# First keys and values with the contraction outermost, from row tiles of the weights, context loaded ahead of x

**Profile.** The page is one execution under the profiler, slowest core; times in us unless marked ns, Lnnn a source line. Parts: engine busy times, 40 slices in busy tenths (PEclk is TensorE's granted clock), DMA queues, the critical chain, the costliest instruction groups (busy, mean ns, idle before and its releaser), DMA issues.

```text
span 482.4 us, 7389 instructions; the slowest of 8 cores (477.1 to 482.4 us)
## 1 busy us (share of the span) xinstructions
PE 450.6 (93%) x2676; PEld 174.7 (36%) x2676; DVE 392.7 (81%) x428; ACT 288.4 (60%) x396; POOL 209.4 (43%) x213
## 2 busy tenths in 40 slices
...
DMA packets 30307, 32.43 MB, mean 67 GB/s; under 512 B 5424, under 2 KB 21936, under 8 KB 30272
## 3 DMA queue, kind: packets, MB, share of 16 engines
...
...
## 4 chain that ended last, share of the span: by engine, by line
PE 65%; DVE 17%; issue 5%; ACT 4%; DMA 4%; SPq 2%; POOL 2%; DVEq 0%; ACTq 0%; POOLq 0%
PE banks L892 14%; PE banks L893 13%; PE banks L894 13%; PE banks L1027 8%; PE banks L1017 8%; DVE shared L832 7%; DVE maxima L816 6%; PE banks L996 3%; DMA lower_tri<-lower 2%; ACT shared L634 2%; PE banks L1035 2%; PE banks L958 2%; PE banks L1050 2%; SPq L378 2%; DMA x_buf<-x 1%
## 5 line engine op out<-in xcount | busy, mean ns | idle before, releaser
L816 DVE TENSOR_REDUCE maxima<-banks 128x4 f32<-128x2048 f32 x64 | 146.4, 2287 | 19.2 <-PE banks L996 18.5
L634 ACT ACTIVATE shared<-banks 128x1024 f32<-128x1024 f32 x128 | 125.5, 1025 | 39.5 <-PE banks L1017 38.3
L832 DVE TENSOR_TENSOR shared<-shared 128x2048 f32<-128x2048 f32 x48 | 115.6, 2414 | 3.9 <-PE banks L1027 2.3
L1017 PE MATMUL banks<-q_stack,k_stack 97*128 97x512 f16 x256 | 69.4, 381 | 2.9 <-ACT shared L634 0.9
L1027 PE MATMUL banks<-shared,v_buf 128*32 128x512 f32 x512 | 65.6, 603 | 0.3 <-ACT shared L634 0.3
L492 POOL TENSOR_TENSOR o_buf<-den_blocks,o_buf 128x512 f32<-128x512 f32 x16 | 30.2, 1888 | 57.7 <-DVE den_blocks L845 56.3
L496 POOL TENSOR_TENSOR o_lo<-o_buf,o_hi 128x512 f16<-128x512 f32 x16 | 25.0, 1565 | 55.3 <-ACT o_hi L649 55.3
L454 POOL TENSOR_TENSOR ln_tmp<-ln_tmp,minus_half 128x2 f32<-128x2 f32 (+1 forms) x36 | 20.9, 581 | 48.1 <-DVE ln_tmp L718 46.1
L1017 PEld LDWEIGHTS banks<-q_stack,k_stack 97*128 97x128 f16 x256 | 20.3, 97 | 54.7 <-ACT shared L634 25.6
L892 PE MATMUL banks<-ctxT_hi,wk_hi 128*128 128x512 f16 x64 | 25.4, 396 | 14.1 <-DVE ctxT_lo L796 14.0
L996 PE MATMUL banks<-k_buf,q_buf 32*128 32x512 f16 x256 | 26.4, 390 | 6.2 <-DVE maxima L816 5.6
...
## 6 DMA issues: line engine op xcount, KB each, us to landing
...
```

The costliest lines, as they stand in the source:

```text
L634: act.activation(probs(s)[:, 2 * pr:2 * pr + 2, :], banks[:, bank:bank + 2, :], ACT.Exp, scale=EXP_SCALE).then_inc(exp_done.sem, 1)
L816: dve.tensor_reduce(maxima[:, HT * g:HT * g + HT, qt], banks[:, bank:bank + HT, :], AX_X, ALU.max)\
L832: dve.tensor_tensor(probs(TT * g), probs(TT * g), probs(n), ALU.add).then_inc(sum_s.sem, 1)
L1017: last = pe.matmul(banks[:, bank + j, :], k_stack[0:STACK + 1, h, P * kt:P * kt + P], q_stack[0:STACK + 1, h, :], start=True, stop=True)
```

**Starting point.**

| what | before |
|---|---|
| median of the runs | 484.64 us |
| the profiled execution | 484.15 us |
| its span on the slowest core | 482.4 us |
| spans of the 8 cores | 477.1 to 482.4 us |
| TensorE busy | 450.6 us (93%) |
| VectorE busy | 392.7 us (81%) |
| ScalarE busy | 288.4 us (60%) |
| GpSimd busy | 209.4 us (43%) |
| chain that ended last | PE 65%, DVE 17%, issue 5%, ACT 4%, DMA 4% |
| first matmul | 13.99 us |
| maxima of batch 0 (L816) | begin at 28.7, the last at 82.4 us |

**Reference program.**

```python
x = x + _L0_xattn_ref(_layernorm(x), ctx_1024, ctx_1024, Wq, bq, Wk, bk, Wv, bv, Wo, bo)
#   q = LN(x) @ Wq.T + bq;  k = ctx @ Wk.T + bk;  v = ctx @ Wv.T + bv
#   softmax(q k^T / sqrt(32)) v, heads joined, @ Wo.T + bo
x = x + _L0_ffn_ref(_layernorm(x), Wg, bg, W1, W2)
#   logits = x @ Wg.T + bg; softmax over the best 2; gelu(x W1^T) W2^T, scaled by 2 and by the gate
```

**Change tried.** The weights for keys and values are both loaded as four row tiles (128 rows, all 512 columns), each contiguous in memory. In batch 0 the keys and the values are computed with the contraction tile outermost: unit `KT:0.n` (or `VT:0.n`) adds the products of contraction tile n to all four output tiles, which stand in four PSUM banks at once; it needs only row tile n of the weight and tile n of the context. The low parts of both weights are now written by VectorE in one operation from the unscaled weight, where GpSimd wrote most of them from a scaled copy made by ScalarE. The values' half units of later batches wait for half the context only. The context is issued ahead of x, and the orders of all engines and all batches are new; the work in each of the later batches is the same.

```diff
 PE_ORDER = """
-Ka:0.0@1 XT:0.0@4 XT:0.1@5 Ka:0.1@2 XT:0.2@6 XT:0.3@3 Kb:0.0@1 Kb:0.1@2 Qa:0.0@6 Qb:0.0@6 Qa:0.1@4 B:0.0@0
...
+KT:0.0@4 KT:0.1@4 VT:0.0@0 KT:0.2@4 KT:0.3@4 VT:0.1@0 VT:0.2@0 XT:0.0@6 XT:0.1@4 XT:0.2@7 XT:0.3@5 VT:0.3@0
+Qa:0.0@5 Qb:0.0@5 B:0.0@0 Qa:0.1@7 Qb:0.1@7 B:0.1@0 Qa:0.2@4 Qb:0.2@4 B:0.2@0 Ka:1.0@6 Va:1.0@5 B:0.3@0 Vb:1.0@5
...
 SP_ORDER = """
-LK:0.0 LX:0.0 LX:0.1 LX:0.2 LB:0.0 LX:0.3 LC:0.0 LC:0.1 LK:0.1 LC:0.2 LS:0.0 LI:0.0 LQ:0.0 LK:0.2 LC:0.3 LQ:0.1
-LQ:0.2 LQ:0.3 LV:0.0 LX:1.0 LK:0.3 LO:0.0 SKK:0.0 L1:0.0 SKQ:0.0 LC:1.0 LR:0.0 L2:0.0 SKK:0.1 LC:2.0 RD:0.0
...
+LC:0.0 LK:0.0 LC:0.1 LC:0.2 LK:0.1 LK:0.2 LQ:0.0 LB:0.0 LC:0.3 LV:0.0 LX:0.0 LK:0.3 LX:0.1 LI:0.0 LV:0.1 LX:0.2
+LX:0.3 LS:0.0 LQ:0.1 LV:0.2 LV:0.3 LX:1.0 LQ:0.2 LC:1.0 LQ:0.3 SKK:0.0 LO:0.0 L1:0.0 SKK:0.1 L2:0.0 LR:0.0
...
+            def load_rows(w, t):
+                sp.dma_start(stage[w][:, t, :], dram_of[w].rearrange("(t p) d -> p t d", p=P)[:, t, :])\
+                  .then_inc(piece_in[w, t].sem, DMA)
...
+                if kind in ("PKl", "PVl"):
                     w = kind[1].lower()
                     dve.wait_ge(piece_hi[w].sem, n + 1)
+                    dve.scalar_tensor_tensor(out=w_lo[w][:, n, :], in0=stage[w][:, n, :], scalar=SCALE_W,
+                                             in1=w_hi[w][:, n, :], op0=ALU.mult, op1=ALU.subtract)\
+                       .then_inc(row_lo[w].sem, 1)
...
+                elif kind == "KT":
+                    pe.wait_ge(row_lo["k"].sem, n + 1)
+                    pe.wait_ge(ctxT_lo_s.sem, ctxT_lo_s.at(b, n + 1))
+                    for m in range(DT):
+                        out_m = slice(P * m, P * m + P)
+                        last = three(banks[:, bank + m, :],
+                                     lambda t: w_hi["k"][:, t, out_m], lambda t: w_lo["k"][:, t, out_m],
+                                     lambda t: ctxT_hi[:, t, :], lambda t: ctxT_lo[:, t, :], range(n, n + 1))
+                        if n == DT - 1:
+                            last.then_inc(k_ps.sem, 1)
+                elif kind == "VT":
+                    pe.wait_ge(row_lo["v"].sem, n + 1)
+                    pe.wait_ge(ctxT_lo_s.sem, ctxT_lo_s.at(b, n + 1))
...
                 elif kind in ("Va", "Vb"):
-                    if b == 0 and kind == "Va":
-                        pe.wait_ge(weight_lo["v"].sem, 1)
-                    pe.wait_ge(ctxT_lo_s.sem, ctxT_lo_s.at(b, DT))
+                    pe.wait_ge(ctxT_lo_s.sem, ctxT_lo_s.at(b, DT // 2 if kind == "Va" else DT))
```

More of the change, by code:

```diff
@@ L30 @@
[L30 to L34, removed]
@@ new lines @@
+Kb:1.0@6 B:0.4@0 Va:1.1@7 Vb:1.1@7 B:0.5@0 BO:0.0@4 B:0.6@0 Va:1.2@6 Qa:0.3@7 B:0.7@0 XT:1.0@5 Vb:1.2@6 B:0.8@0
+Qb:0.3@7 Va:1.3@4 B:0.9@0 Vb:1.3@4 Ka:1.1@7 B:0.10@0 MT:0.0@5 XT:1.1@6 Kb:1.1@7 B:0.11@0 Ka:1.2@5 B:0.12@0
+Kb:1.2@5 S:0.0@6 B:0.13@0 XT:1.2@7 S:0.1@4 Ka:1.3@6 B:0.14@0 S:0.2@4 Kb:1.3@6 S:0.3@4 B:0.15@0 PV:0.0@7 S:0.4@4
+PV:0.1@7 S:0.5@0 S:0.6@4 S:0.7@2 XT:1.3@6 S:0.8@0 PV:0.2@7 MT:0.1@4 S:0.9@2 PV:0.3@7 S:0.10@0 S:0.11@2 PV:0.4@5
+S:0.12@0 DEN:0.0@4 S:0.13@6 S:0.14@2 PV:0.5@5 S:0.15@6 S:0.16@0 S:0.17@2 PV:0.6@5 PV:0.7@5 S:0.18@0 S:0.19@2
@@ new lines @@
+Qa:1.0@7 S:0.20@0 S:0.21@4 S:0.22@2 PV:0.8@6 DEN:0.1@0 S:0.23@4 Qb:1.0@7 S:0.24@2 S:0.25@4 PV:0.9@6 PV:0.10@6
+S:0.26@2 S:0.27@4 Qa:1.1@7 Qb:1.1@7 B:1.0@0 PV:0.11@6 PV:0.12@4 PV:0.13@4 B:1.1@0 Va:2.0@6 Qa:1.2@5 S:0.28@2
+S:0.29@0 Qb:1.2@5 S:0.30@2 Vb:2.0@6 S:0.31@0 Va:2.1@7 B:1.2@0 DEN:0.2@5 PV:0.14@4 PV:0.15@4 DEN:0.3@5 Va:2.2@6
+Vb:2.1@7 B:1.3@0 Vb:2.2@6 OP:0.0@7 B:1.4@0 OP:0.1@5 PO:0.0@7 PO:0.1@5 B:1.5@0 OP:0.2@6 PO:0.2@6 OP:0.3@4
+PO:0.3@4 B:1.6@0 Va:2.3@5 Qa:1.3@4 Ka:2.0@7 B:1.7@0 Kb:2.0@7 Qb:1.3@4 B:1.8@0 Vb:2.3@5 T:0.0@6 Ka:2.1@7 B:1.9@0
@@ new lines @@
+T:0.1@5 T:0.2@4 Kb:2.1@7 T:0.3@6 MT:1.0@5 B:1.10@0 Ka:2.2@4 Kb:2.2@4 B:1.11@0 LG:0.0@5 W1a:0.0@6 W1b:0.0@6
+S:1.0@0 W1a:0.1@4 S:1.1@2 W1a:0.2@7 GT:0.0@5 B:1.12@0 W1b:0.1@4 W1b:0.2@7 GB:0.0@5 B:1.13@0 GB:0.1@4 W1a:0.3@6
+W1b:0.3@6 GB:0.2@4 GB:0.3@7 B:1.14@0 W2a:0.0@5 S:1.2@6 W2a:0.1@4 B:1.15@0 W2b:0.0@5 W2b:0.1@4 S:1.3@6 S:1.4@0
+PV:1.0@3 S:1.5@4 W2a:0.2@2 S:1.6@6 W2b:0.2@2 W2a:0.3@1 W2b:0.3@1 S:1.7@4 Ka:2.3@2 S:1.8@6 S:1.9@4 Kb:2.3@2
+S:1.10@6 S:1.11@0 PV:1.1@3 MT:1.1@5 PV:1.2@3 DEN:1.0@4 PV:1.3@3 PV:1.4@6 S:1.12@4 S:1.13@2 S:1.14@0 Ka:3.0@7
@@ new lines @@
+S:1.15@4 PV:1.5@6 S:1.16@0 S:1.17@2 PV:1.6@6 S:1.18@4 S:1.19@0 S:1.20@2 PV:1.7@6 PV:1.8@4 S:1.21@0 S:1.22@2
+DEN:1.1@6 S:1.23@0 PV:1.9@4 PV:1.10@4 S:1.24@0 S:1.25@2 XT:2.0@5 Kb:3.0@7 S:1.26@0 XT:2.1@6 XT:2.2@5 PV:1.11@4
+S:1.27@2 PV:1.12@6 XT:2.3@5 S:1.28@0 S:1.29@2 PV:1.13@6 S:1.30@4 DEN:1.2@0 PV:1.14@6 S:1.31@2 Qa:2.0@5 PV:1.15@6
+Qb:2.0@5 Qa:2.1@6 B:2.0@0 DEN:1.3@4 Qa:2.2@5 Qb:2.1@6 B:2.1@0 Qb:2.2@5 Qa:2.3@4 B:2.2@0 Qb:2.3@4 OP:1.0@6
+B:2.3@0 PO:1.0@6 OP:1.1@4 B:2.4@0 PO:1.1@4 OP:1.2@6 B:2.5@0 PO:1.2@6 OP:1.3@4 PO:1.3@4 Va:3.0@5 Vb:3.0@5
@@ new lines @@
+Va:3.1@4 T:1.0@6 B:2.6@0 Vb:3.1@4 Ka:3.1@5 T:1.1@4 B:2.7@0 T:1.2@6 Kb:3.1@5 Va:3.2@4 MT:2.0@7 B:2.8@0 Vb:3.2@4
+T:1.3@6 Va:3.3@7 B:2.9@0 Vb:3.3@7 S:2.0@4 LG:1.0@6 S:2.1@2 W1a:1.0@4 B:2.10@0 W1a:1.1@5 S:2.2@6 W1b:1.0@4
+W1b:1.1@5 B:2.11@0 GT:1.0@6 W1a:1.2@7 GB:1.0@6 GB:1.1@5 GB:1.2@4 B:2.12@0 W1b:1.2@7 W1a:1.3@5 GB:1.3@6 B:2.13@0
+W1b:1.3@5 W2a:1.0@4 S:2.3@0 W2a:1.1@5 S:2.4@2 S:2.5@6 W2b:1.0@4 W2b:1.1@5 B:2.14@0 W2a:1.2@7 S:2.6@4 W2b:1.2@7
+B:2.15@0 PV:2.0@5 XT:3.0@7 W2a:1.3@4 S:2.7@0 W2b:1.3@4 XT:3.1@6 S:2.8@2 S:2.9@0 PV:2.1@5 PV:2.2@5 S:2.10@2
@@ new lines @@
+XT:3.2@4 S:2.11@0 S:2.12@6 PV:2.3@5 PV:2.4@2 MT:2.1@0 XT:3.3@3 S:2.13@6 S:2.14@4 PV:2.5@2 PV:2.6@2 DEN:2.0@1
+S:2.15@6 S:2.16@4 Qa:3.0@3 Qb:3.0@3 S:2.17@4 S:2.18@6 PV:2.7@2 DEN:2.1@1 S:2.19@4 PV:2.8@7 S:2.20@2 S:2.21@0
+PV:2.9@7 S:2.22@2 S:2.23@4 S:2.24@0 Qa:3.1@6 S:2.25@2 S:2.26@4 Qb:3.1@6 B:3.0@0 DEN:2.2@5 Qa:3.2@4 B:3.1@0
+Qb:3.2@4 Ka:3.2@5 B:3.2@0 PV:2.10@7 Kb:3.2@5 B:3.3@0 PV:2.11@7 Qa:3.3@6 B:3.4@0 S:2.27@4 Qb:3.3@6 B:3.5@0
+PV:2.12@5 Ka:3.3@7 B:3.6@0 Kb:3.3@7 PV:2.13@5 B:3.7@0 OP:2.0@7 B:3.8@0 MT:3.0@6 OP:2.1@4 S:2.28@0 S:2.29@2
@@ new lines @@
+S:2.30@0 S:2.31@2 S:3.0@0 S:3.1@2 S:3.2@0 PV:2.14@5 B:3.9@0 DEN:2.3@6 PV:2.15@5 B:3.10@0 PV:3.0@6 OP:2.2@5
+B:3.11@0 PO:2.0@7 PO:2.1@4 PO:2.2@5 B:3.12@0 OP:2.3@7 S:3.3@4 PO:2.3@7 S:3.4@2 S:3.5@0 PV:3.1@6 S:3.6@2 S:3.7@4
+PV:3.2@6 B:3.13@0 PV:3.3@6 S:3.8@4 S:3.9@4 S:3.10@6 B:3.14@0 S:3.11@6 T:2.0@4 B:3.15@0 T:2.1@5 PV:3.4@4 S:3.12@6
+PV:3.5@4 T:2.2@5 S:3.13@0 MT:3.1@3 S:3.14@6 T:2.3@2 S:3.15@0 DEN:3.0@5 PV:3.6@4 S:3.16@6 S:3.17@0 PV:3.7@4
+S:3.18@2 S:3.19@6 LG:2.0@5 W1a:2.0@4 S:3.20@0 S:3.21@6 S:3.22@2 PV:3.8@5 PV:3.9@5 PV:3.10@5 DEN:3.1@1 S:3.23@2
@@ new lines @@
+W1a:2.1@0 S:3.24@6 S:3.25@2 W1b:2.0@4 S:3.26@6 W1b:2.1@0 S:3.27@2 PV:3.11@5 GT:2.0@7 PV:3.12@6 DEN:3.2@0
+GB:2.0@7 GB:2.1@5 W1a:2.2@4 S:3.28@0 W1b:2.2@4 S:3.29@2 W1a:2.3@7 S:3.30@0 W1b:2.3@7 S:3.31@0 OP:3.0@3 PV:3.13@6
+PV:3.14@6 DEN:3.3@0 PV:3.15@6 GB:2.2@2 GB:2.3@0 OP:3.1@1 OP:3.2@2 PO:3.0@3 PO:3.1@1 PO:3.2@2 OP:3.3@0 PO:3.3@0
+W2a:2.0@6 W2b:2.0@6 W2a:2.1@0 W2a:2.2@4 T:3.0@3 T:3.1@2 W2b:2.1@0 T:3.2@5 T:3.3@1 W2b:2.2@4 W2a:2.3@6 LG:3.0@5
+W2b:2.3@6 W1a:3.0@3 W1b:3.0@3 W1a:3.1@7 W1b:3.1@7 GT:3.0@0 W1a:3.2@1 GB:3.0@0 GB:3.1@7 GB:3.2@2 GB:3.3@5
@@ L69 @@
+W1a:3.3@4 W1b:3.2@1 W1b:3.3@4 W2a:3.0@7 W2a:3.1@6 W2a:3.2@1 W2b:3.0@7 W2a:3.3@4 W2b:3.1@6 W2b:3.2@1 W2b:3.3@4
 """
 ACT_ORDER = """
[L71 to L74, removed]
@@ L95 @@
-CO:3.3 GH:2.2 OH:3.3 N2:3.0 N2:3.1 LU:2.3 GH:2.3 N2:3.2 TH:3.0 TH:3.1 N2:3.3 TH:3.2 EC:2.0 TH:3.3 EC:2.1 GE:3.0
-EC:2.2 LU:3.0 GC:3.0 LU:3.1 GH:3.0 EC:2.3 GH:3.1 LU:3.2 LU:3.3 GH:3.2 GH:3.3
+CTh:0.0 PKh:0.0 PKh:0.1 CTh:0.1 CTh:0.2 PKh:0.2 PQh:0.0 PVh:0.0 PKh:0.3 CTh:0.3 PVh:0.1 Kh:0.0 Kh:0.1 Kh:0.2
+Kh:0.3 PVh:0.2 PQh:0.1 PVh:0.3 NM:0.0 NM:0.1 NM:0.2 NM:0.3 XTh:0.0 XTh:0.1 XTh:0.2 PQs:0.1 XTh:0.3 Vc:0.0 Vc:0.1
+Vc:0.2 PQh:0.2 CTh:1.0 Vc:0.3 Qh:0.0 PQh:0.3 PQs:0.2 CTh:1.1 CTh:1.2 Qh:0.1 CTh:1.3 PQs:0.3 SM:0.0 NM:1.0 Qh:0.2
@@ new lines @@
+WOh:0.0 WOs:0.0 NM:1.1 W1h:0.0 Kh:1.0 Vc:1.0 Vc:1.1 W2h:0.0 W1s:0.0 NM:1.2 Vc:1.2 W2s:0.0 Qh:0.3 NM:1.3 XTh:1.0
+MR:0.0 XTh:1.1 Kh:1.1 Vc:1.3 Kh:1.2 EX:0.0 XTh:1.2 EX:0.1 EX:0.2 EX:0.3 CTh:2.0 Kh:1.3 EX:0.4 CTh:2.1 EX:0.5
+EX:0.6 EX:0.7 EX:0.8 EX:0.9 XTh:1.3 EX:0.10 MR:0.1 EX:0.11 CO:0.0 EX:0.12 EX:0.13 EX:0.14 EX:0.15 EX:0.16
+EX:0.17 CO:0.1 EX:0.18 EX:0.19 CTh:2.2 EX:0.20 EX:0.21 CTh:2.3 EX:0.22 EX:0.23 Qh:1.0 EX:0.24 EX:0.25 OH:0.0
+EX:0.26 EX:0.27 Qh:1.1 CO:0.2 EX:0.28 EX:0.29 Qh:1.2 EX:0.30 EX:0.31 OH:0.1 Vc:2.0 CO:0.3 OH:0.2 Vc:2.1 Vc:2.2
@@ new lines @@
+OH:0.3 N2:0.0 N2:0.1 Kh:2.0 N2:0.2 Qh:1.3 Vc:2.3 TC:0.0 N2:0.3 TH:0.0 TH:0.1 TC:0.1 TH:0.2 TC:0.2 MR:1.0 TH:0.3
+Kh:2.1 TC:0.3 Kh:2.2 EX:1.0 GE:0.0 EX:1.1 GC:0.0 LU:0.0 LU:0.1 LU:0.2 GH:0.0 GH:0.1 LU:0.3 GH:0.2 GH:0.3 EX:1.2
+EC:0.0 EC:0.1 EX:1.3 EX:1.4 EX:1.5 EX:1.6 EC:0.2 EC:0.3 EX:1.7 EX:1.8 EX:1.9 CTh:3.0 Kh:2.3 CTh:3.1 MR:1.1
+CTh:3.2 EX:1.10 CTh:3.3 EX:1.11 CO:1.0 EX:1.12 EX:1.13 EX:1.14 EX:1.15 OH:1.0 EX:1.16 EX:1.17 EX:1.18 EX:1.19
+EX:1.20 CO:1.1 EX:1.21 EX:1.22 EX:1.23 NM:2.0 NM:2.1 EX:1.24 XTh:2.0 NM:2.2 EX:1.25 XTh:2.1 XTh:2.2 NM:2.3
@@ new lines @@
```

(81 more changed lines are left out.)

156 lines of the change are left out of this document (40 added, 116 removed).

**Forecast.** TensorE was taken to set the pace over most of the run, so time could be won only at the start. 484.6 - 7 + 3 + 1 = 481.6 us, then 481.4 with a little less waiting before the output bias; range 476.5 to 486.0.

**After the run.** The edit hardly moved the run time (+0.48%).

| what | before | after |
|---|---|---|
| median of the runs | 485.04 us | 486.99 us |
| ratio to before | | 1.0048 (1.0033 to 1.0063) |
| the profiled execution, its span | 484.15 us, 482.4 us | 489.12 us, 487.3 us |
| spans of the 8 cores | 477.1 to 482.4 us | 479.5 to 487.3 us |
| mean granted TensorE clock of the cores | 0.990 to 0.998 | 0.963 to 0.986 |

The change made the kernel slower by about 2 us, 0.5%. The profiled execution after the change, 489.12 us, is the longest of its eight; the mean clock of the cores over all eight is 0.978.

A forecast was written before the change was run, and what follows sets the result against it.

The forecast's parts named there:

- earlier first matmul: At the start: context and a key-weight row tile in front bring the first matmul from 13.99 to about 7 us, -7 us.
- waits for the values' weights: In the first projections: TensorE waits for row tiles of the values' weights, still landing beyond 20 us, about +3 us.
- late maxima: Batch 0: x lands later, first maximum near 36 us instead of 28.74; mostly absorbed by VectorE's free time, +1 us.
- other waits: Before the output bias: a little of the wait may go too, taking the sum from 481.6 to 481.4 us.
- new orders of the later batches: Later batches: the new orders move the same work; given nothing, with a spread of 2 us either way.
- the slow clock at the beginning stays, so it gives nothing: At the start: first matmuls last 0.63 us against 0.38 later; this slow clock was expected to stay, worth nothing.
- The way named as the strongest to the other side: First maximum slips 8 us, VectorE, 92% busy in the third quarter, never recovers, TensorE waits for maxima; about 487 us.
- The sum: Whole kernel: 484.6 - 7 + 3 + 1 = 481.6 us, lowered to 481.4 for the wait before the output bias.
- The range: Whole kernel: 476.5 to 486.0 us around the predicted 481.4 us.

**Why the prediction was wrong: the saving came, and the clock took it back.**

The measured outcome was 486.99 us against 485.04 before, ratio 1.0048; forecast were 481.4 us and a faster kernel, from a sum of -7 us (earlier first matmul), +3 (waits for the values' weights), +1 (late maxima) and a little for other waits.

- **The main cause.** On the chip of the comparison the new kernel lost granted TensorE clock (PEclk, the share of 2.4 GHz), in stretches at 0.81: its cores had a mean of 0.963 to 0.986 in the profiled execution, against 0.990 to 0.998 before. Up to 240 us its slowest core missed 11.7 us of clock (window length times missing clock), the old one 2.8 (1.1 of it at 0.81), and this difference of 8.9 us outweighs the 7.8 us by which the first matmul came earlier. The same kernel, unchanged, took 479.92 us against 483.38 before on a chip where those windows showed a clock of 1.00: ratio 0.9928 (0.9889 to 0.9967). From the one chip to the other the new kernel moved by 7.1 us, the old one by 1.7. Neither the late maxima nor the new orders of the later batches can have turned the sign, as the same program has both on the two chips.
- **The step that failed** was "the slow clock at the beginning stays, so it gives nothing". It looked only at the lower level (1.2 GHz) of the first matmuls and put the clock of all that follows at nothing. The trace of before already had a stretch, from 27 us on, where matmuls took 0.44 us instead of 0.38 (window 24 to 36 us: clock 0.91), after TensorE had been packed since 14 us. The change packs it from 6 us on, and the stretches became more: near 19 us, 50 us and 200 us on every core, at 128 us on two. With only the start new and the old orders from 92 us on, the clock still read 0.91 at 48 to 60 us and 0.96 at 200 to 220 on the better die; on the same chip two kernels with the old start read 1.00 on all cores in both windows. So it is the new start that brings them. By which property of the start (its earliness, its packing or the row of K and V projections without a break) was not tried.
- **The earlier start** was right: first matmul forecast at about 7 us, measured at 6.19, a gain of 7.8 us.
- **Waits for the values' weights**, forecast at 3 us, were mis-sized: TensorE stood idle 0.93 us before the second row tile of the keys and 0.28 us before the first of the values. On the chip without stretches at 0.81, where it consumes faster, it was idle 1.9 us from 12 to 36 us in all.
- **The late maxima** were forecast to begin near 36 us with a cost of 1 us. They began at 38.7 us, and at 36.7 us on the chip without stretches at 0.81. With half as much to reduce in batch 0 the kernel with the new start ended 1.4 us earlier at equal clock (476.7 against 478.1 us on one die), the old one not at all. So 1.4 us, close to the term.
- **The way named as the strongest to the other side**, VectorE never making up its late start, did not happen: with VectorE busy 23.42 of 24 us from 60 to 84 us the new kernel was 3.5 us faster on the chip without stretches at 0.81. That the way was priced at about 487 us, and 486.99 us was measured, is coincidence.
- **The new orders of the later batches** were given nothing, with 2 us either way. The one run meant to price them, the kernel before with the new orders from about 235 us on, stood still for 6 us where the two were joined and prices nothing. But they are not nothing: before 400 us the clock falls to its lower level, 1.2 GHz, for longer. From 340 to 400 us the cores read 0.89 to 0.97 with the new orders, also on the chip without stretches at 0.81 and with all weights zero, and 0.97 or 1.00 with the old ones, also behind the new start. From the spans of cores with more and less of it (477.7 us at a mean clock of 0.986, 475.2 us at 0.996) I estimate up to 2.5 us on the slowest core. What else the new orders do stays unpriced.
- **The sum** of -3.2 us comes close to what the schedule is worth on a chip without stretches at 0.81 (-3.5 us measured), but in part by luck. With the terms as measured (first matmul there at 5.98 us against 13.59 in the old kernel with zero weights, so -7.6; waits +1.9; maxima +1.4) it would be -4.3 us; 0.8 us went to something that was put at nothing. The stretches at 1.2 GHz before 400 us are a candidate, not shown. The range had no room for the part of the stretches at 0.81.

The Trainium skill, in "TensorE: Matmul & The Clock Gate", Part 1, names a peak-current limit that brings a die to 13/16 of its 2.4 GHz, 0.8125. The figure fits the 0.81 of these stretches, in which a matmul starts every 0.26 us instead of every 0.22. It also says the limit depends on the data, and zero operands do not reach it; no run here bears on that, since the kernels with all weights set to zero ran on chips where the old kernel kept its clock with the real weights too (0.998 on average).
